# Two cross-attention and mixture-of-experts layers on one core: token-major expert rows, the combination inside the routed block, a shared expert with stationary weights, a bias added ahead, and rounds that run into each other

### Which function is being tuned?

```python
x = x + L0_xattn(layernorm(x), ctx, pos, pos, ...)        # x: (4, 256, 256) float32, ctx: (4, 256, 128)
x = x + L0_ffn(layernorm(x), ...)                         # 16 experts, top 2, and a shared expert
x = x + L1_xattn(layernorm(x), ctx, ...)                  # ... @ Wo + bo
x = x + L1_ffn(layernorm(x), ...)

def L1_ffn(x, gate_w, shared_gate_w, w13, w2, se_gate_up_w, se_down_w):   # x: 1024 tokens x 256
    gu = x @ se_gate_up_w.T                                # shared expert, inner width 704
    shared = silu(gu[:, :704]) * gu[:, 704:] @ se_down_w.T
    shared = shared * sigmoid(x @ shared_gate_w.T)
    probs = softmax(x @ gate_w.T)                          # 60 experts
    weights, sel = top_k(probs, 4)
    cw = zeros((1024, 60)).at[rows, sel].add(weights)
    for e in range(60):                                    # inner width 176
        gu_e = x @ w13[e].T
        h = silu(gu_e[:, :176]) * gu_e[:, 176:]
        acc = acc + cw[:, e] * (h @ w2[e].T)
    return shared + acc
```

### Which lines change?

- The output bias of both attentions is no longer a third product on TensorE; it is loaded to all partitions and VectorE adds it to x ahead of the projection. The clearing of semaphores on VectorE moves from the start of the attention to just before the last two tiles.
- A write of split parts in the preparation of the second attention moves from ScalarE's queue to SyncE's.
- The shared expert runs in 12 units (two halves of 512 tokens, six slices of 128 inner values, the last of 64) with its weights as stationary operand and 512 tokens moving. The hidden values come out with the inner width on the partitions, so they are not transposed. A product with zeros (bfloat16, 512 columns) opens each output bank.
- The rank sums follow unit 0, and the tables follow from unit 3, two to a unit.
- The rows in `x_rows` and `y_rows` are ordered by token and then by choice.
- Gathers, transpositions and copies of x run ahead over the end of a round; after the last round eight gathers that nothing uses are waited for. The conditions of the rounds are nested.
- The combination is part of the routed block: its loads wait for a mark of GpSimd, are issued by SyncE and ScalarE in turn, and VectorE does all adds, the first of them over 512 values at once.

```diff
-        ow, ob = m.k_tm[:, 0:KD, :], m.k_tm[0:1, KD, :]
+        ow, ob = m.k_tm[:, 0:KD, :], m.k_tm[:, KD, :]
...
-            sp.dma_start(ob, b_dram.partition_broadcast(1)).then_inc(ob_ld, 16)
+            sp.dma_start(ob, b_dram.partition_broadcast(P)).then_inc(ob_ld, 16)
...
-                    pe.wait_ge(ob_ld, 16)
                 pe.wait_ge(at_ready, i + 1)
                 if 0 < i < NT - 1:
                     pe.wait_ge(out_used, i)
-                matmul_tile(nc, ps[:, out_bank(i) + 1, 0:D], m.xT, i, ow, ob, m.ones_row[:]).then_inc(out_ps, 1)
+                matmul_tile(nc, ps[:, out_bank(i) + 1, 0:D], m.xT, i, ow).then_inc(out_ps, 1)
...
-            m.clear_sems(dve)
...
+            def biased(i):
+                if i == 0:
+                    dve.wait_ge(ob_ld, 16)
+                chain.link(nc.vector.tensor_tensor(m.xs[:, i, :], m.xs[:, i, :], ob, ALU.add))
...
+                if 0 <= n - OUT < NT - 2:
+                    biased(n - OUT)
+            for i in (NT - 2, NT - 1):
+                biased(i)
+            m.clear_sems(dve)
             for i in (NT - 2, NT - 1):
                 added(i)
...
         written(0)
+        written(1)
...
-        act.wait_ge(lo_ready, 2)
-        split_writes(act, m, m.stacks[lay.name], Q_SPLITS[1], part_dma)
...
+HALVES, TILES = 2, NT // 2
+UNITS = HALVES * CH
+MASK_UNIT, TABLE_UNIT = 0, 3
+HBUF, YSH = 3, 3
 XBUF, YBUF, FETCH = 11, 4, 8
+FETCH_UNIT, FETCH_AT = UNITS - 3, (0, 2, 5, FETCH)
...
-            for e in range(SH1):
-                sp.dma_start(sw13[:, e, :, :], io["L1_shared_w13"][e].rearrange("(c p) n -> p c n", p=P)
-                             ).then_inc(sw_loaded[e], 16)
-                sp.dma_start(sw2[:, e, :, :], io["L1_shared_w2"][e].rearrange("(c p) n -> p c n", p=HC)
-                             ).then_inc(sw_loaded[e], 16)
+            for c in range(CH):
+                own = slice(2 * c * P, min(2 * (c + 1) * P, 2 * I1S))
+                sp.dma_start(sw13[:, :, own], io["L1_shared_w13"].rearrange("(k p) n -> p k n", p=P)[:, :, own]
+                             ).then_inc(sw_loaded[c], 16)
+                if c == 1:
+                    sp.dma_start(sw2[:, 0:CH - 1, :], io["L1_shared_w2"][0:(CH - 1) * P, :].rearrange(
+                        "(c p) n -> p c n", p=P)).then_inc(sw2_loaded, 16)
+                    sp.dma_start(sw2[0:LAST, CH - 1, :], io["L1_shared_w2"][(CH - 1) * P:I1S, :]
+                                 ).then_inc(sw2_loaded, 16)
...
-                sp.dma_start(m.x_rows[j * T:(j + 1) * T, :].rearrange("(i p) d -> p i d", p=P), m.xn[:]
+                sp.dma_start(m.x_rows[0:ROWS, :].rearrange("(i p j) d -> j p i d", p=P, j=TOP1)[j], m.xn[:]
...
-            def gate_up(k):
-                i, e = k // SH1, k % SH1
-                if i == 0:
-                    pe.wait_ge(sw_loaded[e], 32)
-                if k >= 2:
-                    pe.wait_ge(silu_done, k - 1)
-                for c in range(KD):
-                    ins = nc.tensor.matmul(ps[:, k % 2, 0:2 * I1], m.xT[:, c, i * P:(i + 1) * P], sw13[:, e, c, :],
-                                           start=(c == 0), stop=(c == KD - 1))
+            def gate_up(q):
+                h, c = q // CH, q % CH
+                if h == 0:
+                    pe.wait_ge(sw_loaded[c], 16)
+                if q >= 2:
+                    pe.wait_ge(silu_done, q - 1)
+                for a in range(2 if c < CH - 1 else 1):
+                    own = slice((2 * c + a) * P, (2 * c + a + 1) * P)
+                    for k in range(KD):
+                        ins = nc.tensor.matmul(ps[:, 2 * (q % 2) + a, :], sw13[:, k, own],
+                                               m.xT[:, k, h * TILES * P:(h + 1) * TILES * P],
+                                               start=(k == 0), stop=(k == KD - 1))
                 ins.then_inc(gu_ps, 1)
 
-            def turn_hid(k):
-                pe.wait_ge(hid_done, k + 1)
-                if k >= 2:
-                    pe.wait_ge(ht_done, k - 1)
-                for c in range(2):
-                    ins = nc.tensor.transpose(ps[0:HC, 2 + k % 2, c * P:(c + 1) * P],
-                                              hid[:, k % 2, c * HC:(c + 1) * HC], m.ident[:])
-                ins.then_inc(ht_ps, 1)
-
-            def outputs(k):
-                i, e = k // SH1, k % SH1
-                pe.wait_ge(ht_done, k + 1)
-                if e == 0 and i >= 2:
-                    pe.wait_ge(y_copied, i - 1)
-                for c in range(2):
-                    ins = nc.tensor.matmul(ps[:, 4 + i % 2, 0:D], hidT[:, k % 2, c * P:(c + 1) * P], sw2[:, e, c, :],
-                                           start=(e == 0 and c == 0), stop=(e == SH1 - 1 and c == 1))
-                ins.then_inc(y_ps, 1)
+            def outputs(q):
+                h, c = q // CH, q % CH
+                rows = P if c < CH - 1 else LAST
+                pe.wait_ge(hid_done, q + 1)
+                if q == 0:
+                    pe.wait_ge(sw2_loaded, 32)
+                for t in range(TILES):
+                    if c == 0 and h > 0:
+                        pe.wait_ge(y_copied, (h - 1) * TILES + t // 2 * 2 + 2)
+                    if c == 0 and t % 2 == 0:
+                        nc.tensor.matmul(ps[:, 4 + t // 2, :], zeros_bf[:, 0:P], zeros_bf[:], start=True, stop=False)
+                    nc.tensor.matmul(ps[:, 4 + t // 2, (t % 2) * D:(t % 2 + 1) * D],
+                                     hid[0:rows, q % HBUF, t * P:(t + 1) * P], sw2[0:rows, c, :],
+                                     start=False, stop=(c == CH - 1 and t % 2 == 1)).then_inc(y_ps, 1)
...
-            turn_hid(0)
-            for k in range(STEPS):
-                if k + 2 < STEPS:
-                    gate_up(k + 2)
-                if k + 1 < STEPS:
-                    turn_hid(k + 1)
-                outputs(k)
-                if k == MASK_STEP:
+            for q in range(UNITS):
+                if q + 2 < UNITS:
+                    gate_up(q + 2)
+                if TABLE_UNIT < q <= TABLE_UNIT + NT // 2:
+                    table(2 * (q - TABLE_UNIT) - 1)
+                outputs(q)
+                if q == MASK_UNIT:
                     ranks()
-                if TABLE_STEP <= k < TABLE_STEP + NT:
-                    table(k - TABLE_STEP)
+                if TABLE_UNIT <= q < TABLE_UNIT + NT // 2:
+                    table(2 * (q - TABLE_UNIT))
...
-            def silu(k):
-                act.wait_ge(gu_ps, k + 1)
-                if k >= 2:
-                    act.wait_ge(hid_done, k - 1)
-                nc.scalar.activation(act_g[:, k % 2, :], ps[:, k % 2, 0:I1], ACT.Silu)
-                nc.scalar.copy(lin[:, k % 2, :], ps[:, k % 2, I1:2 * I1]).then_inc(silu_done, 1)
+            def silu(q):
+                b, last = 2 * (q % 2), q % CH == CH - 1
+                rows, up = (slice(0, LAST), ps[LAST:2 * LAST, b, :]) if last else (slice(0, P), ps[:, b + 1, :])
+                act.wait_ge(gu_ps, q + 1)
+                if q >= 2:
+                    act.wait_ge(hid_done, q - 1)
+                if q >= HBUF:
+                    act.wait_ge(y_ps, TILES * (q - HBUF + 1))
+                nc.scalar.activation(hid[rows, q % HBUF, :], ps[rows, b, :], ACT.Silu)
+                nc.scalar.copy(lin[rows, q % 2, :], up).then_inc(silu_done, 1)
...
-                nc.scalar.activation(ysh[:, i % 2, :], ps[:, 4 + i % 2, 0:D], ACT.Identity, scale=m.gate[:, i:i + 1]
-                                     ).then_inc(y_copied, 1)
+                if i >= YSH:
+                    act.wait_ge(added, i - YSH + 1)
+                nc.scalar.activation(ysh[:, i % YSH, :], ps[:, 4 + i % TILES // 2, i % 2 * D:(i % 2 + 1) * D], ACT.Identity,
+                                     scale=m.gate[:, i:i + 1]).then_inc(y_copied, 1)
 
...
+            for q in range(2, UNITS):
+                silu(q)
+                if q % CH == 1:
+                    for t in range(TILES):
+                        shared_tile((q // CH - 1) * TILES + t)
+            for t in range(TILES):
+                shared_tile(NT - TILES + t)
...
         def _(pool):
-            def multiply(k):
-                pool.wait_ge(silu_done, k + 1)
-                if k >= 2:
-                    pool.wait_ge(ht_ps, k - 1)
-                nc.gpsimd.tensor_tensor(hid[:, k % 2, :], act_g[:, k % 2, :], lin[:, k % 2, :], ALU.mult
+            def multiply(q):
+                rows = slice(0, P if q % CH < CH - 1 else LAST)
+                pool.wait_ge(silu_done, q + 1)
+                nc.gpsimd.tensor_tensor(hid[rows, q % HBUF, :], hid[rows, q % HBUF, :], lin[rows, q % 2, :], ALU.mult
                                         ).then_inc(hid_done, 1)
 
...
+            for q in range(UNITS):
+                multiply(q)
+                if q % CH == 1 and q > CH:
+                    for t in range(TILES):
+                        add_tile((q // CH - 1) * TILES + t)
+                if q == FETCH_UNIT:
```

(184 more changed lines are left out.)

5 lines of the change are left out of this document (removed).

### Where does the old version spend its time?

How to read it: one execution, slowest core, us unless ns; L and a number is a source line. 1 busy time by engine, 2 the same in 40 slices (tenths; PEclk the granted TensorE clock), 3 DMA queues, 4 the chain that set the end, 5 groups by cost and what they waited for, 6 DMA issues and landing times. The chain is left out here.

```text
span 857.7 us, 12541 instructions
## 1 busy us (share of the span) xinstructions
PE 716.2 (84%) x3952; PEld 468.4 (55%) x3952; DVE 431.4 (50%) x1166; ACT 334.1 (39%) x738; POOL 300.3 (35%) x468
## 2 busy tenths in 40 slices
PE   1758888887999999965699987999989999994950
PEld 1533444445667666543255545678757777773640
DVE  4667888622315677576766323577313333331226
ACT  1325788743232234123176652432333333331310
POOL 4430111110443232210023330241647777774633
PEclk9976999995899999986599995899999999997885
DMA  3283222004003245535223005960129999995317
GB/s 104 76 270 92 58 58 58 3 1 112 21 1 88 82 134 160 161 78 148 87 60 91 2 1 147 314 157 1 38 58 297 298 283 270 266 288 169 86 52 245
DMA packets 106087, 105.38 MB, mean 123 GB/s; under 512 B 10581, under 2 KB 101112, under 8 KB 106016
## 3 DMA queue, kind: packets, MB, share of 16 engines
q1 hardware_dynamic: 96144, 83.14, 34.0%
q0 software_dynamic: 7424, 19.00, 7.8%
q10 hardware_dynamic: 2448, 2.36, 0.8%
HBM read 76.96 MB, written 27.36 MB: 122 GB/s over the span
## 5 line engine op out<-in xcount | busy, mean ns | idle before, releaser
L723 DVE TENSOR_REDUCE l_mx<-ps 128x2 f32<-128x512 f32 (+2 forms) x256 | 125.2, 550 | 44.6 <-PE ps L593 41.0
L785 ACT ACTIVATE l_prob<-ps 128x1024 f32<-128x1024 f32 x96 | 98.4, 1026 | 29.5 <-PE ps L623 29.2
L593 PE MATMUL ps<-l_ks,l_qs 48*128 48x256 bf16 (+1 forms) x384 | 73.8, 306 | 21.5 <-DVE l_mx L723 14.4
L1222 DVE SCALAR_TENSOR_TENSOR xs<-ps,comb,xs 128x256 f32<-128x256 f32 x128 | 56.0, 483 | 68.9 <-PE ps L962 68.7
L1916 POOL DMA_INDIRECT y_rows<-f_yb,row x72 | 71.0, 986 | 42.7 <-DVE f_yb L2040 29.3
L1591 POOL DMA_INDIRECT xg<-x_rows,row x72 | 71.8, 997 | 29.5 <-issue 18.7
L2026 DVE TENSOR_TENSOR f_hid<-f_act_g,ps 128x176 f32<-128x176 f32 x72 | 24.3, 338 | 107.2 <-ACT f_act_g L2002 107.1
L638 PE MATMUL ps<-l_prob,v 128*9 128x256 f32 (+1 forms) x768 | 71.3, 395 | 1.1 <-ACT l_prob L785 1.1
L1036 POOL TENSOR_TENSOR r_ehid<-r_erelu 128x512 f32<-128x512 f32 x32 | 34.6, 1083 | 81.6 <-ACT r_erelu L1114 81.6
L951 PE MATMUL ps<-xT,f_up 128*128 128x512 f32 x128 | 60.3, 595 | 1.7 <-DMA f_down<-in_L_down 1.7
L962 PE MATMUL ps<-f_down,r_ehid 128*128 128x256 f32 x256 | 60.8, 380 | 0.2
(11 more groups left out here) (255 smaller groups left out, 1311.0 us busy)
## 6 DMA issues: line engine op xcount, KB each, us to landing
ew<-in_L_w SPq DMA_DIRECT2D x18, 704.0 KB
ew13b<-in_L_w SPq DMA_DIRECT2D x12, 704.0 KB
ew<-in_L_w SPq DMA_DIRECT2D x18, 352.0 KB
ew2b<-in_L_w SPq DMA_DIRECT2D x12, 352.0 KB
ew13b<-in_L_w SPq DMA_DIRECT2D x12, 352.0 KB
x_rows<-xn SPq DMA_DIRECT2D x4, 1024.0 KB, 10.7
cs_yt<-y_rows SPq DMA_DIRECT2D x8, 512.0 KB, 8.3
l_k_stacks<-part SPq DMA_DIRECT2D x8, 384.0 KB, 3.2
```

Of the source, the lines that this page charges most:

```text
L593: ins = nc.tensor.matmul(ps[:, score_bank(n) + k, qt * S:(qt + 1) * S], qs[row:row + R, u % NBUF, col, qt * P:(qt + 1) * P], ks[row:row + ...
L723: ins = nc.vector.reduce_max(mx[:, u % 2, :, s, head], one[:, :, lo:hi], AX_X)
L785: nc.scalar.activation(prob[:, n % PROBS, :, :, :].rearrange("p h k q -> p (h k q)"), ps[:, 2 + 2 * (n % 2):4 + 2 * (n % 2), :].rearrange( ...
L1222: nc.vector.scalar_tensor_tensor(m.xs[:, i, :], m.ps[:, 2 + t, 0:D], m.comb[:, i, 2 * g + k // 2:2 * g + k // 2 + 1], m.xs[:, i, :], ALU.m ...
```

### What were the times without the change?

| | before |
|---|---|
| median of 3 runs | 857.32 us (856.65 to 858.76) |
| time of the profiled execution | 859.55 us |
| its span | 857.7 us |
| granted TensorE clock, mean | 0.897 |
| TensorE busy (matmul) | 716.2 us (84%) |
| VectorE busy | 431.4 us (50%) |
| ScalarE busy | 334.1 us (39%) |
| GpSimd busy | 300.3 us (35%) |
| DMA | 105.38 MB, mean 123 GB/s |

### Did it help?

Run time went down by 4.5%.

The kernel after the change takes 820.07 us (median of 10 runs, 818.52 to 822.25), against 858.04 us before it on the same chip (855.3 to 865.15); the ratio is 0.9553, with a 95% interval of 0.9526 to 0.958. That is 38 us off, where 29 were forecast; the time lies in the forecast range.

The account below looks back on a forecast made before the run. TensorE was taken to set the time where the change acts most. 857.3 us less 12 (join), 12 (shared expert), 3 (combination) and 3 (bias), plus 1 (useless gathers), gave 828 us, range 817 to 841.

Parts of the forecast that it names:

- 1 us of loss: Last blocks: eight useless gathers, 1 us each, lie beside them on GpSimd, which is nearly full; +1 us.
- The bias: Both attentions: fewer products, partly hidden; -3 us.
- The shared expert: Shared expert: transpositions go, down products fall from 128 records to 96; -14 us estimated, 2 us given back, -12 us.
- The join: Round join after 60 blocks: gathers running ahead remove TensorE's 10.27 us gap and the slow clock after it; -12 us.
- The combination: Combination: adds that took 0.83 us lose GpSimd as working neighbour, and one barrier goes; -3 us.
- The fear: Blocks: token-major scatters land later, result buffers hold blocks back; 36 us more, 864 us; chance of slower 0.05.

### Why was the prediction right, and which of its sizes were wrong?

The forecast was 828 us, from 30 us of gain in four places and 1 us of loss; it came to 820 us, 38 us of gain. Direction and places were right, but no term had its right size, one gain had no term, and misses to both sides cancelled in part. That the sum came within 8 us owes something to this luck.

- **The bias, forecast at 3 us for both attentions, is the large miss.** "Fewer products in both attentions, partly hidden": nothing of it was hidden. The tiles' output phase is paced by TensorE, and in the second attention each tile lost 0.77 of its 3.65 us; in the first, VectorE's first six adds of the projection took 15.6 us and take 11.7. Putting the bias product back on TensorE alone cost 12.6 us by the timed ratios (0.97 against 0.9553). Its one traced execution is only 5.8 us longer: the attentions are 12.3 us longer in it, and other stretches, one of them at a higher granted clock, are 6.4 us shorter. The Trainium skill (TensorE: Matmul & The Clock Gate, LDWEIGHTS) says that a weight load takes as long with few rows as with 128, since its columns count; the trace agrees: 184 ns for the one-row load against 190 ns for the full one, and a median of 478 ns for its matmul records against 380. By these numbers a product of one row costs what a full one does.
- **The semaphore clears had no term at all.** They had stood between the preparation's last VectorE operation and the first maxima, for 3.28 us in which TensorE waited for those maxima. Moving them back alone brought the 3.28 us of idle time back and made the second attention 3.4 us longer in the trace; the times alone, 5.2 us more with intervals that overlap, would not show it. Bias and clears together make nearly all of the attentions' 14.4 us, against 3 forecast: 4.6 us in the first attention, and 6.0 and 3.4 us in the second.
- **The shared expert, forecast at 12 us, gave 7.7.** The sum for its units came out: 89.3 us became 77.7, that is 11.6, read from the two traces; no run put the old units back. What failed is that the gain was taken to reach the blocks. GpSimd's last gather had ended 1.06 us before the end of TensorE's last product, and now ends 1.65 us after it; TensorE's wait between the stages grew from 3.23 to 6.37 us. Moving the final adds away from GpSimd left 5.78 us; moving three of the eight gathers into the next stage as well left 2.56 us. So the adds hold the last 0.6 us of the wait and the gathers 3.2 us before that. The last 0.7 us of the loss lie between TensorE's first transposition and the first scatter, 8.7 us before and 9.5 after, and were not looked into.
- **The join, forecast at 12 us, with 1 us of loss for GpSimd: both too small.** The join is worth 14.7 us: with the old ends of rounds the blocks take 191.1 us, with the new ones and no spare gathers 176.4. The loss is 6.1 us. The step that failed is that the eight useless gathers "lie beside the last blocks". GpSimd, at 2.57 us for a block's gather and scatter against TensorE's 2.49 us a block, was the slower engine, and the last eight scatters each stood behind a useless gather. It had been as slow before the change (two scatters 2.57 us apart, 699.18 to 701.75), but there the gathers stopped eight blocks early and GpSimd caught up: the last scatter started 1.4 us after TensorE's end, and now starts 8.1 us after it. Without them the kernel took 814.97 us, and the last scatter started 1.4 us after TensorE's end again. The net is 8.6 us where 11 were forecast.
- **The combination, forecast at 3 us, gave 5.4.** From the last scatter to the first load it fell from 8.5 to 4.4 us, since the loads wait for a mark and no longer for the end of a stage; the adds of eight tiles fell from about 14.8 us (840.75 to 855.5) to 12.3 (807.22 to 819.5), and the first load's landing gave 1.2 us back. The Trainium skill (SBUF — State Buffer, SBUF: two separate sides) says that a VectorE operation with two SBUF inputs and a GpSimd operation that reads SBUF shut each other out of one pair of ports, for a whole instruction; the trace agrees: adds that took 0.83 to 0.97 us beside GpSimd's take 0.42 us in every tile. These parts are read from the two traces; no run took them apart.
- **The fear, later landings of scatters in token order, did not come true**: the median from issue to landing is 6.5 us, against 6.7 before.

The main cause of the measured outcome is thus not one part. TensorE set the pace of the attentions' output and of the shared expert and stood still at the join. It was relieved of the bias products (10.6 us by the traces: 4.6 in the first attention, before against after, and 6.0 in the second, where they were put back; 12.6 us timed when they were put back), of the wait at the join (8.6 us net, shown by restoring it), of a quarter of the shared expert's down products and its transpositions (7.7 us net) and of 3.4 us of waiting for clears; the combination added 5.4 us. Together these are 35.7 of the 36.1 us by which the traces differ. Of the bias's part, 3.9 us in each attention lie between the first and the sixth tile's add, and most of the rest in the last two tiles: 0.8 us in the first attention (before against after), and 1.8 in the second, where it took 11.86 us from the sixth add to the eighth with the bias product put back and 10.02 us without.

### What carries over to other kernels?

Price a bias product by its records and not by its rows: where TensorE sets the pace, as here, moving it to an engine with room in the same phase gave back its full time. When a queue on GpSimd is as slow as the engine that it serves, or slower, work that runs ahead past the end is not free: count what stands in front of the last useful item. And when a stage gets shorter, look at which engine now reaches its end last; here gathers of which the last ended 1.65 us after TensorE's last product cost the next stage some 3 us.

### What did the runs show of the hardware that was not expected?

- With the last adds on VectorE, the next stage started 4.0 us after the end of GpSimd's last indirect gather, 599.09 to 603.07 us, though the last add had ended at 598.62 us and TensorE's last product at 597.29. With the last gather of the stage ended 3.3 us ahead of TensorE's last product, the start followed the last VectorE add by 1.2 us. Before and after the change the start came 4.3 and 4.7 us after the last gather, but also 1.9 and 2.0 us after a later add of GpSimd. The Trainium skill (Perfetto Trace Analysis, DMA Instruction — SWDGE (GPSIMD)) says that the end which the profiler gives such an instruction is that of descriptor generation, not of the data's movement; the trace agrees, with landings a median of 6.5 us after issue for the scatters, and 0.99 us for the instruction. That the stage's end waits for the movement is a reading, not shown.
- Clearing a stage's semaphores on VectorE took 3.28 us and shows only as idle time put down to issue.
- Removing a one-row product also shortened its full-size neighbour, from 0.96 to 0.86 us until the next instruction.
- GpSimd's indirect gathers and scatters follow each other at 2.57 us a pair, 0.97 and 0.99 us each with 0.30 us before each, in both kernels.
